# Expert outputs added by an accumulating scatter into two per-token accumulators, and stack rows interleaved

## The edit

The destination of a result tile is the token's row instead of the row of token and choice. Two DRAM tensors, `token_sums`, each of 128 dummy rows and 2048 token rows, are cleared by 18 transfers from a zeroed tile during the second batch of attention. The scatter of tile k adds into accumulator k mod 2, and waits until the scatter of tile k - 2 has landed. In the tail 8 pairs of tiles are loaded, 256 KB from each accumulator, added by one instruction and then to the residual by another; the order of the shared expert's steps, the sums and the stores there is changed, and the stores are 8 instead of 16. Apart from that, block i of a stack now goes to partitions i, i + 6, i + 12, ... instead of 16 i to 16 i + 15, for both operands alike.

```diff
@@ -111,20 +111,21 @@
 SH_STEPS = B * SC
 SH_BATCHES = 2
 SH_UPS = (SH_BATCHES + 1) * SC
-Z_RING = 12
-POOL_TILES = (2, 5, 8, 11, 13)
-VECTOR_TILES = [_t for _t in range(NT) if _t not in POOL_TILES]
-
-SH_AT = {0: SH_UPS, 3: SH_UPS + 1, 6: SH_UPS + 2, 9: SH_UPS + 3}
-SH_SUM_AT = {5: SH_BATCHES, 11: SH_BATCHES + 1}
-GATES_AHEAD = 2
-assert len(SH_AT) == SH_STEPS - SH_UPS and len(SH_SUM_AT) == B - SH_BATCHES
+PAIRS = NT // 2
+POOL_PAIRS = (1, 3, 5)
+VECTOR_PAIRS = [_t for _t in range(PAIRS) if _t not in POOL_PAIRS]
+SH_PAIRS = {SH_UPS: (0,), SH_UPS + 1: (2,), SH_UPS + 2: (4,), SH_UPS + 3: (6, 7)}
+STORES = {SH_UPS: (0,), SH_UPS + 1: (1, 2, 3), SH_UPS + 2: (4,), SH_UPS + 3: (5, 6, 7)}
 
 STAGES_AT = stage_plan()
 FIRST_SLOT = min(STAGES_AT)
 LAST_SLOT = ALL + 4
 ROUTE_SLOT = {b: UNITS * BG * (b + 1) + 51 for b in range(B - 1)}
 ROUTE_STEPS = 8
+
+CLEAR_TILES = 2
+CLEARS = 2 * -(-(NT + 1) // CLEAR_TILES)
+CLEAR_SLOTS = [UNITS * BG + 36 + n for n in range(CLEARS)]
 PLACE_STEPS = 3
 SCATTER_GAP = 3
 STACK_FROM, STACK_GAP = 8, 2
@@ -187,7 +188,7 @@
 def build(nc, x, ctxn, ctxT, wkT, wqT, wcT, bk, bq, bc, rwT, rb, sgT, suT, sdT, wall, out):
     slot_rows = nc.dram_tensor("slot_rows", (NO_TOKENS + P, ROW), F32, kind="Internal").ap()
 
-    choice_rows = nc.dram_tensor("choice_rows", (N * TOPK + SLOTS, D), F32, kind="Internal").ap()
+    token_sums = [nc.dram_tensor(f"token_sums{i}", (P + N, D), F32, kind="Internal").ap() for i in range(2)]
     parts_d = nc.dram_tensor("parts", (B, 2, 3, D, T), BF16, kind="Internal").ap()
     with ExitStack() as ctx:
         def sb(name, shape, dt=F32):
@@ -245,8 +246,7 @@
         xg, yo, xT = chunks(xg, UNROLL), chunks(yo, UNROLL), [chunks(xT0, C), chunks(xT1, C)]
         gate, hidden = ring[0:2], ring[2:4]
         gate_up = [chunks(g, 2 * C) for g in gated]
-        zring = [chunks(z, TOPK) for z in cut(weights, [TOPK * D] * Z_RING)]
-        zsum = [chunks(z, 2) for z in cut(weights, [TOPK * D] * Z_RING + [2 * D] * 4)[Z_RING:]]
+        zpair = [z.rearrange("p (i t d) -> p i t d", i=2, t=2) for z in cut(weights, [4 * D] * PAIRS)]
 
         bk_s = sb("bk_s", [P, C])
         bq_s = sb("bq_s", [P, C])
@@ -283,7 +283,6 @@
         region_e = sb("region_e", [P, E])
         region_p = sb("region_p", [E, 1])
         my_row = sb("my_row", [P, SLOT_TILES])
-        dummy = sb("dummy_row", [P, SLOT_TILES])
         before = sb("before", [P, P], BF16)
         upto = sb("upto", [E, 2, E], BF16)
         onesb = sb("onesb", [P, P], BF16)
@@ -349,6 +348,7 @@
         dchain = sem("dchain")
         pchain = sem("pchain")
         stored = sem("stored")
+        cleared = sem("cleared")
         filled = sem("filled")
         ld_sh = sem("ld_sh")
         ld_w = sem("ld_w")
@@ -387,7 +387,7 @@
         dest_cp = sem("dest_cp")
         z_out = [sem(f"z_out{i}") for i in range(UNROLL)]
 
-        ld_z = [sem(f"ld_z{i}") for i in range(Z_RING)]
+        ld_z = [sem(f"ld_z{i}") for i in range(PAIRS)]
         z_sum = sem("z_sum")
         pool_sum = sem("pool_sum")
@@ -426,18 +426,23 @@
 
         def wait_summed(eng, t):
 
-            if t in POOL_TILES:
-                eng.wait_ge(pool_sum, POOL_TILES.index(t) + 1)
+            if t >= PAIRS - 2:
+                eng.wait_ge(sd_out, 2 * (B - 1) + t - (PAIRS - 2) + 1)
+            elif t in POOL_PAIRS:
+                eng.wait_ge(pool_sum, POOL_PAIRS.index(t) + 1)
             else:
-                eng.wait_ge(z_sum, VECTOR_TILES.index(t) + 1)
-
-        def sum_tile(eng, link, t, n, sums, done):
-
-            z, a = zring[t % Z_RING], sums[n % 2]
-            eng.wait_ge(ld_z[t % Z_RING], 16 * (t // Z_RING + 1))
-            link(eng.tensor_tensor(a, z[:, 0:2, :], z[:, 2:4, :], ALU.add))
-            link(eng.tensor_tensor(a[:, 0, :], a[:, 0, :], a[:, 1, :], ALU.add))
-            eng.tensor_tensor(xres[:, t, :], xres[:, t, :], a[:, 0, :], ALU.add).then_inc(done, 1)
+                eng.wait_ge(z_sum, VECTOR_PAIRS.index(t) + 1)
+
+        def sum_pair(eng, link, t, done):
+
+            z, r = zpair[t], xres[:, 2 * t:2 * t + 2, :]
+            eng.wait_ge(ld_z[t], 32)
+            link(eng.tensor_tensor(z[:, 0, :, :], z[:, 0, :, :], z[:, 1, :, :], ALU.add))
+            total = eng.tensor_tensor(r, r, z[:, 0, :, :], ALU.add)
+            if t >= PAIRS - 2:
+                link(total)
+            else:
+                total.then_inc(done, 1)
 
         @block.sync
         def _(sp):
@@ -485,7 +490,7 @@
                 sp.wait_ge(parts_out[n % 2], 16 * (n // 2 + 1))
                 dst, which = (qs[b % 2], Q_PART) if name == "Q" else (ks[b % 2], K_PART)
                 for i, s in enumerate(which):
-                    sp.dma_start(dst[i * HD:(i + 1) * HD, c * H // C:(c + 1) * H // C, :],
+                    sp.dma_start(dst[i:SHIFT_ROW:BLOCKS, c * H // C:(c + 1) * H // C, :],
                                  parts_d[b, int(name == "Q"), s, c * P:(c + 1) * P].rearrange("(h d) t -> d h t", d=HD))\
                         .then_inc(opnd_first[c], 16)
@@ -498,7 +503,7 @@
                     if b >= 2:
                         sp.wait_ge(s_full, UNITS * BG * (b - 1))
                 dst, which = (qs[b % 2], Q_PART) if name == "Q" else (ks[b % 2], K_PART)
-                sp.dma_start(dst[i * HD:(i + 1) * HD, :, :],
+                sp.dma_start(dst[i:SHIFT_ROW:BLOCKS, :, :],
                              parts_d[b, int(name == "Q"), which[i]].rearrange("(h d) t -> d h t", d=HD))\
                     .then_inc(opnd[b % 2], 16)
@@ -524,6 +529,12 @@
                     load_values(2)
                 if s == UNITS * BG + 12:
                     load_values(3)
+                if s in CLEAR_SLOTS:
+                    i, n = divmod(CLEAR_SLOTS.index(s), CLEARS // 2)
+                    rows = slice(n * P * CLEAR_TILES, min((n + 1) * P * CLEAR_TILES, P + N))
+                    tiles = (rows.stop - rows.start) // P
+                    sp.dma_start(token_sums[i][rows, :].rearrange("(n p) d -> p n d", p=P),
+                                 zeros[:, 0:D].unsqueeze(1).to_broadcast([P, tiles, D])).then_inc(cleared, 16)
                 if s == 12:
                     sp.wait_ge(zero_rdy, 1)
                     sp.dma_start(slot_rows[NO_TOKENS:NO_TOKENS + P, :], zeros[:, :]).then_inc(filled, 16)
@@ -576,12 +587,11 @@
 
             for i in range(UNROLL):
                 sp.wait_ge(z_out[i], 16 * (SLOT_TILES // UNROLL))
-            for t in range(NT):
-                if t >= Z_RING:
-                    wait_summed(sp, t - Z_RING)
-                first = SLOTS + t * P * TOPK
-                sp.dma_start(zring[t % Z_RING], choice_rows[first:first + P * TOPK, :].rearrange("(p j) d -> p j d", j=TOPK))\
-                    .then_inc(ld_z[t % Z_RING], 16)
+            for t in range(PAIRS):
+                rows = slice(P * (2 * t + 1), P * (2 * t + 3))
+                for i in range(2):
+                    sp.dma_start(zpair[t][:, i, :, :], token_sums[i][rows, :].rearrange("(t p) d -> p t d", p=P))\
+                        .then_inc(ld_z[t], 16)
 
         @block.tensor
         def _(pe):
@@ -947,13 +957,13 @@
             for k in range(SLOT_TILES - BODY, SLOT_TILES + DEPTH):
                 step(k, k % UNROLL, load_offsets(k + 1, 1)[0] if k + 1 < SLOT_TILES else None)
 
-            gates = sorted(SH_AT)
-            for t in range(NT):
-                while gates and gates[0] - GATES_AHEAD <= t:
-                    shared_gate(SH_AT[gates.pop(0)])
-                wait_summed(act, t)
-                act.dma_start(out[t * P:(t + 1) * P, :], xres[:, t, :]).then_inc(stored, 16)
-            act.wait_ge(stored, 16 * NT)
+            for k, pairs in STORES.items():
+                shared_gate(k)
+                for t in pairs:
+                    wait_summed(act, t)
+                    act.dma_start(out[2 * t * P:2 * (t + 1) * P, :].rearrange("(t p) d -> p t d", p=P),
+                                  xres[:, 2 * t:2 * t + 2, :]).then_inc(stored, 16)
+            act.wait_ge(stored, 16 * PAIRS)
 
         @block.gpsimd
         def _(pool):
@@ -997,8 +1007,7 @@
                 indices(iota_p[:, :], [[1, 1]], 0, 1)
                 indices(region_e[:, :], [[REGION, E]], 0, 0)
                 indices(region_p[:, :], [[1, 1]], 0, REGION)
-                indices(dummy[:, :], [[P, SLOT_TILES]], 0, 1)
-                link(pool.iota(iota_j[:, :], [[P * TOPK, NT], [1, TOPK]], base=SLOTS, channel_multiplier=TOPK))
+                link(pool.iota(iota_j[:, :], [[P, NT], [0, TOPK]], base=P, channel_multiplier=1))
                 link(pool.tensor_copy(xrow[:, :, M_DEST:M_DEST + TOPK], iota_j[:, :].rearrange("p (t j) -> p t j", j=TOPK)))
                 link(pool.memset(mask[:, 0, 0, :], 0.0))
                 link(pool.memset(onesb[:, :], 1.0))
@@ -1078,12 +1087,18 @@
 
             def scatter(k, r):
 
+                if isinstance(k, int) and k == 0:
+                    pool.wait_ge(cleared, 16 * CLEARS)
```

(30 more changed lines are left out.)

## What the kernel has to compute

```python
kh, qh, vh = heads(k @ Wk.T + bk), heads(q @ Wq.T + bq), heads(v)      # q = layernorm(x), k = v = ctx
att = softmax(einsum('bhqd,bhkd->bhqk', qh, kh) / sqrt(16))
x = x + merge(einsum('bhqk,bhkd->bhqd', att, vh)) @ Wc.T + bc

flat = layernorm(x).reshape(B * T, D)                                   # 2048 tokens
scores = softmax(flat @ router_w.T + router_bias)
topk_scores, topk_idx = top_k(scores, 4);  topk_scores /= topk_scores.sum(-1, keepdims=True)
h = silu(einsum('nd,ehd->neh', flat, gate_w)) * einsum('nd,ehd->neh', flat, up_w)
expert_out = einsum('neh,edh->ned', h, down_w)
out = (take(expert_out, topk_idx) * topk_scores[..., None]).sum(axis=1) # 4 expert rows per token
out = out + silu(flat @ sgate_w.T) * (flat @ sup_w.T) @ sdown_w.T
x = x + out
```

## Baseline

| what | before |
|---|---|
| median of 3 runs | 603.86 us (603.85 to 608.12) |
| the profiled execution: its own time | 600.88 us |
| its span in the profile | 599.1 us |
| TensorE busy in the span | 514.3 us (86%) |
| VectorE busy | 387.8 us (65%) |
| ScalarE busy | 311.0 us (52%) |
| GpSimd busy | 289.5 us (48%) |
| chain that ended last, by engine | PE 56%, DVE 17%, DMA 13%, SPq 5%, issue 5%, ACT 2%, POOL 1% |

### One profiled run, no edit

How to read it: one execution, slowest core, us unless ns; L and a number is a source line. 1 busy time by engine, 2 the same in 40 slices (tenths; PEclk the granted TensorE clock), 3 DMA queues, 4 the chain that set the end, 5 groups by cost and what they waited for, 6 DMA issues and landing times.

```text
span 599.1 us, 11364 instructions
## 1 busy us (share of the span) xinstructions
PE 514.3 (86%) x2875; PEld 298.1 (50%) x2876; DVE 387.8 (65%) x1239; ACT 311.0 (52%) x641; POOL 289.5 (48%) x385
## 2 busy tenths in 40 slices
PE   2646987999789987997989898999999999999990
PEld 0222222334333333232424365548999999999650
DVE  2547886857877867778782445426666666666486
ACT  1311655676465754564558313016777777878100
POOL 4626450141721580701525017744777777777462
PEclk9777989999999989898999999999999999999996
DMA  8797595029900199400201597775555556554692
GB/s 221 174 176 183 131 127 54 29 88 143 127 7 29 53 155 245 94 2 10 84 1 57 240 441 271 235 244 154 178 173 170 170 162 185 172 172 149 237 413 88
DMA packets 59512, 90.57 MB, mean 151 GB/s; under 512 B 7478, under 2 KB 50262, under 8 KB 58966
## 3 DMA queue, kind: packets, MB, share of 16 engines
q1 hardware_dynamic: 49494, 66.69, 45.0%
q0 software_dynamic: 7680, 21.37, 10.4%
q10 hardware_dynamic: 2304, 2.10, 1.0%
HBM read 55.56 MB, written 34.28 MB: 150 GB/s over the span
## 4 chain that ended last, share of the span: by engine, by line
PE 56%; DVE 17%; DMA 13%; SPq 5%; issue 5%; ACT 2%; POOL 1%; DVEq 0%; POOLq 0%; ACTq 0%
PE m_bank L786 14%; PE o_bank L694 7%; PE s_bank L668 6%; DVE mx L1266 6%; PE m_bank L680 5%; DMA weights<-parts 4%; DMA parts<-early 4%; PE s_bank L796 3%; PE s_bank L776 3%; PE misc L796 3%; PE misc L603 3%; SPq L425 2%; DMA weights<-mrow 2%; PE misc L632 2%; PE s_bank L729 1%
## 5 line engine op out<-in xcount | busy, mean ns | idle before, releaser
L1266 DVE TENSOR_REDUCE mx<-m_bank 128x1 f32<-128x512 f32 x256 | 167.1, 684 | 65.2 <-PE m_bank L680 63.5
L881 ACT ACTIVATE weights<-s_bank 128x512 f32<-128x512 f32 x256 | 141.4, 604 | 99.7 <-PE s_bank L668 99.2
L680 PE MATMUL m_bank<-weights 96*128 96x512 bf16 x256 | 99.2, 395 | 18.2 <-DMA weights<-parts 10.7
L1085 POOL DMA_INDIRECT choice_rows<-late,dest_k x96 | 94.4, 983 | 33.9 <-POOL dest_k L1077 22.4
L668 PE MATMUL s_bank<-weights 99*128 99x512 bf16 x256 | 97.5, 389 | 8.4 <-DMA weights<-mrow 7.3
L786 PE MATMUL m_bank<-late,early 128*128 128x128 f32 x768 | 101.5, 275 | 0.2 <-DVE late L1372 0.2
L786 PEld LDWEIGHTS m_bank<-late,early 128*128 128x128 f32 x768 | 93.4, 192 | 0.5 <-ACT early L912 0.4
L1046 POOL DMA_INDIRECT slot_rows<-xrow,slot_i x64 | 62.5, 976 | 48.9 <-DVEq L1254 29.3
L694 PE MATMUL o_bank<-weights 128*32 128x512 f32 x512 | 70.9, 626 | 0.0
L668 PEld LDWEIGHTS s_bank<-weights 99*128 99x128 bf16 x256 | 25.3, 99 | 69.5 <-ACT weights L881 31.1
L912 ACT COPY early<-weights 128x512 f32 x96 | 58.3, 609 | 1.3 <-DVE early L1354 1.3
(11 more groups left out here) (159 smaller groups left out, 772.1 us busy)
## 6 DMA issues: line engine op xcount, KB each, us to landing
late<-slot_rows SPq DMA_DIRECT2D x96, 134.0 KB
weights<-in_wall SPq DMA_DIRECT2D x4, 3072.0 KB, 21.5
weights<-parts SPq DMA_DIRECT2D x36, 256.0 KB, 10.5
weights<-choice_rows SPq DMA_DIRECT2D x16, 512.0 KB, 10.1
parts<-early SPq DMA_DIRECT2D x16, 384.0 KB, 2.9
slot_rows<-zeros SPq DMA_DIRECT2D x33, 134.0 KB
weights<-parts SPq DMA_DIRECT2D x24, 128.0 KB, 4.4
early<-in_ctxT SPq DMA_DIRECT2D x4, 512.0 KB, 5.7
```

The lines of the kernel that those rows point to most:

```text
L680: pe.matmul(m_bank[n % M_BANKS][:, :], qs[b % 2][0:SHIFT_ROW, h, t * P:(t + 1) * P], ks[b % 2][0:SHIFT_ROW, h, :], start=True, stop=True). ...
L881: act.activation(expo[s % P_RING], s_bank[s % S_BANKS][:, :], ACT.Exp, scale=SCALE).then_inc(exp_done, 1)
L1085: pool.indirect_dma_start(choice_rows, bass.IndirectOffsetOnAxis(ap=dest_k[r][:, 0:1], axis=0), yo[:, r, :], None).then_inc(z_out[r], 16)
L1266: dve.tensor_reduce(mx[:, g % 2, t * GH + j:t * GH + j + 1], m_bank[n % M_BANKS][:, :], AX.X, ALU.max, negate=True).then_inc(m_done, 1)
```

## Timing with the edit

Slower: a run takes 10.2% more time than it did.

The changed kernel takes 666.18 us (median of 4 runs, 665.7 to 671.1), the kernel before 604.87 us beside it: a ratio of 1.102 with a 95% interval of 1.095 to 1.109, so 10.2% slower. The profiled execution took 665.7 us, its span is 663.8 us.

The account below looks back on a forecast made before the run. It took stack loads to be limited at their destination, the loop by the wait over two tiles and the tail by TensorE: 603.9 - 15 (stack loads) + 10 (loop) - 8 (tail) = 591 us, range 572 to 634 us.

Parts of the forecast that it names:

- The loop over two tiles: Expert loop: waiting on the scatter two tiles before, with 0.3 us added per landing, gives period 1.65 us, 10 us lost.
- The base of that sum: Expert loop: landing 2.41 us, copy 0.19 us, gaps about 0.4 us make 3.0 us, or 1.50 us per tile.
- The case that the prediction held against itself: Expert loop: added landing time 1.2 us, period 2.1 us, 53 us lost, kernel 634 us; slower by over 1%: chance 0.37.
- Stack rows: Attention and start: loads spread over 96 partitions land faster; three stretches some 3 us each, start 5 to 6 us, together 15 us.
- the 5 to 6 us expected at the start: Start of the kernel: gain where a store of parts takes 6.74 us on the chain behind stack loads.
- Clears: Attention: clearing 4.4 MB falls where the transfers idle and should cost nothing.
- Tail: After the last landing: half the loads and additions, TensorE's 24 us the limit, end near 590 us, 8 us gained.

## Afterwards

### Why the prediction was wrong

The kernel takes 10.2% more time because each of the 96 scatters of the expert loop now adds into rows that the scatter two tiles before may have touched, and must wait for its landing: the loop went from 1.55 to 2.45 us per tile, 85.4 us in all. With four accumulators in place of two and no such wait, additions kept, it ran at 1.95 us per tile and the kernel took 619.6 us. Taking the wait away thus gives back 47.7 us of the 85.4 us; the other 37.7 us come with the addition, which occupies GpSimd 1.57 us per scatter instead of 0.98 us. Taken in the other order the split is different: with the wait kept and the addition left out the loop ran at 1.77 us per tile, so the wait with plain writes costs 20.6 us and the addition on top of it 64.8 us.

- **The loop over two tiles: right in kind, far off in size.** The prediction saw that the new wait ties tile k to tile k - 2, that this stood just below the old period, and that whatever the addition adds to a landing is paid by half in each tile. It put that at 0.3 us per landing, an estimate for which it gave no row, and 10 us in all. This is the step that failed. The median landing of the adding scatters was 3.9 us, 1.5 us more than the 2.4 us of plain ones, and the loop lost 85 us. The sum of the chain closes with these numbers: 3.9 us of landing, 0.2 to 0.3 us until the copy, 0.18 us of copy and 0.47 us of gap are 4.8 us for two tiles, and 4.9 us were measured. The miss of 75 us in the loop is about the whole distance from the forecast 591 us to 666 us; the other terms were off by 0 to 7 us.
- **The base of that sum was too low.** It had 3.0 us for two tiles with plain writes. With plain writes and the wait the loop measured 1.77 us per tile, 3.54 us for two. The 0.54 us are in the traces: a median landing of 2.7 us there instead of the 2.41 us that one row showed, about 0.2 us between a landing and the copy, and 0.43 to 0.48 us ahead of the scatter instead of some 0.4 us. The wait alone costs 20.6 us in 95 periods; the forecast took it to be free.
- **GpSimd's own time was left out.** Nothing in the prediction made the instruction that issues a scatter longer. It went from 0.98 to 1.57 us, and with the rest of the copy and a gap of 0.16 us it bounds the loop at 1.95 us even without the short wait. With the 0.3 us for the landing kept, that alone would have made the loop's loss 38 us instead of 10 us.
- **The case that the prediction held against itself**, a landing 1.2 us longer, had the right mechanism and most of the 1.5 us, but came to 2.1 us per tile, 53 us and 634 us: it started from the same low base.
- **Stack rows: right in kind and near in size.** It was expected that loads spread over 96 partitions land faster and that this gains 15 us. The loads of 256 KB took 5.1 us instead of 10.5 us. With the interleaving alone the kernel before gained 3.1% (18 to 19 us); undoing it in the changed kernel cost 15 us; by the traces, attention ended some 12 us earlier. Of the 5 to 6 us expected at the start, 2.8 us show ahead of the first attention unit. That neighbouring partitions limit a load is what the numbers agree with, in two kernels. The Trainium skill, page "SBUF — State Buffer", section "Door 1: The DMA port swizzle", has groups of four neighbouring partitions share one of 16 ports; an estimate from its formula and its 435 GB/s gives a block of 16 neighbours 4 ports, or 109 GB/s. The trace of before agrees with 107 GB/s at a transfer share of 0.98.
- **Clears: right in cost, loosely placed.** The 4.4 MB were to fall where the transfers idle. They were started from 149.7 to 179.9 us, and up to 168 us the transfers of the kernel before were 0.98 busy. In the changed kernel the faster stack loads had landed by 154 us, and its loop starts no later than in the kernel with the interleaving and no clears. With block rows and clears together attention ended 2.4 us later than in the kernel before, in one trace each.
- **Tail: right in direction, short in size, the limit not the one named.** 8 us were expected from half the loads and half the additions, with TensorE's 24 us of work as the new limit; it measured 12.5 us (41.4 to 28.9 us from the last scatter's start to the end), and 28.7 to 29.5 us in three further kernels with that tail. TensorE was busy 17.8 of the 25 us from 638 to 663 us and isn't on the chain that ended last, which goes from the last landing through a load of 5.76 us to sums on GpSimd and VectorE. What each of the tail's changes gains was not measured apart.

### What to carry to other kernels

Where an accumulating transfer must wait for an earlier one, price the loop as start to landing plus restart, divided by the number in flight, and take the landing of an adding transfer as unknown until measured: a plain one's landing told nothing of it here. Moving a sum from compute engines into the transfers pays only if the bytes and sums saved, here 12.5 us of tail, exceed what the serial chain adds to every tile. And judge the parts of a change by themselves: the interleaving alone made a kernel of 593 us where the kernel before took 612 us, and it was hidden under the loop's loss.

### What the runs showed of the hardware

- An adding scatter of 128 rows of 1 KB kept GpSimd 1.57 us, a plain one 0.98 us, in every kernel and whatever it waited for. Its landing came 3.64 to 6.06 us after its start, median 3.9 us (3.9 us again in the changed kernel with block rows). The medians on record for plain scatters are 2.4 us with up to four in flight and 2.7 us with the short wait, of 24 recorded landings each.
- The addition alone more than doubles the packets of GpSimd's queue at the same number of bytes, and the time that they take. The changed kernel, then the same kernel with the addition left out (packets, MB, share of the 16 engines' span; the queue's other scatters included):

```profile
q0 software_dynamic: 16896, 21.37, 21.0%
```

```profile
q0 software_dynamic: 7680, 21.37, 9.9%
```

  The difference is 9216 packets, 96 for each of the 96 scatters.
- With additions the transfer engines are busy for 0.67 of the loop at 109 GB/s, with plain scatters for 0.58 at 173 GB/s; with four accumulators it was 0.82 at 135 GB/s, so they weren't full in the changed kernel.
- The Trainium skill, page "DMA: Bandwidth & Descriptors", section "Rules for kernel authors", says that an accumulating transfer reads its destination and writes it later, with nothing holding the bytes in between, so that the next one must wait for its semaphore. The longer landing agrees with a read ahead of the write; no run here shows the two apart.
- The same kernel, traced twice, began its loop at 410.3 and at 415.3 us, while the loop itself took 147.4 us both times.
